# A decoder layer on one core: gates computed with tokens as rows, beta diagonals and the inverse's identity moved from GpSimd to ScalarE

## The edit

The gates' product takes xT as the stationary side, so that it gives tokens as rows: one product per batch and 128 channels, all in one bank. VectorE adds the bias (now broadcast to 100 partitions), ScalarE applies the sigmoid in place into gtok, and TensorE transposes the decays to gT after the first group of k. ScalarE writes the beta diagonals of batches 0 and 1, 16 heads each, and MI; GpSimd writes only those from batch 2 on, once the convolutions of k are done. Two groups instead of four of v are projected ahead of the transposes of k. The second scan stands behind the copies of k.

```diff
@@ -74,7 +74,7 @@
     PIECES, SLOTS, EARLY = 12, 4, 5
     LN_EPS, RMS_EPS, L2_EPS = 1e-5, 1e-6, 1e-6
     SCALE = float(D) ** -0.5
-    V_FIRST = 4
+    V_FIRST = 2
 
     with ExitStack() as stack:
         sems = {}
@@ -171,7 +171,7 @@
         Wq = place(cur, "Wq", [P, KC, D])
         CWv = at("CWv", [P, KC, TAPS, P], cur[0])
         Wv = place(cur, "Wv", [P, KC, D])
-        b_ab = place(cur, "b_ab", [32, 1])
+        b_ab = place(cur, "b_ab", [T, 32])
         b_qkv = place(cur, "b_qkv", [P, 3, KC])
         w_conv = place(cur, "w_conv", [P, 3, KC, TAPS])
         ZR = place(cur, "ZR", [P, ROWS // P * XW // ZPARTS])
@@ -286,7 +286,7 @@
                 for j in parts:
                     sp.dma_start(XGd[j * n:(j + 1) * n, :].rearrange("r d -> (r d)").rearrange("(p x) -> p x", p=P), ZR[:, :]).then_inc(S("rows_zero"), 16)
 
-            sp.wait_ge(S("a_first"), 1)
+            sp.wait_ge(S("a_first"), 2)
             sp.dma_start(Ad.rearrange("b h t -> h b t"), gT[0:H, :, :]).then_inc(S("ad_out"), 16)
             sp.wait_ge(S("zr_set"), 1)
             sp.wait_ge(S("ad_out"), 16)
@@ -421,16 +421,9 @@
                 pool.memset(buf[:, :, :, 2 + T:TP], 0.0).then_inc(S("pads_qv"), 1)
             pool.wait_ge(S("masks"), 3)
             pool.wait_ge(S("gtok_ev"), 1)
-            for b in range(B):
-                if b == 2:
-                    pool.wait_ge(S("pk_pe"), 2 * KC)
-                    pool.wait_ge(S("ad_out"), 16)
-                    pool.wait_ge(S("gtok_pe"), 1)
-                    own(pool.memset(MI[:], 0.0))
-                    for i, s0, w in BLK:
-                        pool.memset(MI[:].rearrange("p s a -> p (s a)")[:, s0:s0 + (T + 1) * (w - 1) + 1:T + 1], 1.0).then_inc(S("mi_one"), 1)
-                if b >= 2:
-                    pool.wait_ge(S("e_done"), b - 1)
+            pool.wait_ge(S("cv_done"), KC)
+            for b in range(2, B):
+                pool.wait_ge(S("e_done"), b - 1)
                 pool.tensor_tensor(DI[b % 2][:], gtok[:, b, H:].unsqueeze(2).broadcast_to([T, H, T]),
                                    ident[0:T, 0:T].unsqueeze(1).broadcast_to([T, H, T]), ALU.mult).then_inc(S("di_done"), 1)
 
@@ -570,28 +563,27 @@
                 last.then_inc(S(sem), 1)
 
             pe.wait_ge(S("small_in"), 16 * 4)
-            for hf in (0, 1):
+            for b in range(B):
                 for k in range(KC):
-                    last = mm(PS[2 + hf][0:32, 0:HALF], Wab[:, k, :], xT[:, k, hf * HB:(hf + 1) * HB, :], k == 0, k == KC - 1)
-                last.then_inc(S("gate_pe"), 1)
+                    last = mm(PS[2][0:T, b * 32:(b + 1) * 32], xT[:, k, b, :], Wab[:, k, :], k == 0, k == KC - 1)
+            last.then_inc(S("gate_pe"), 1)
             pe.wait_ge(S("wk_in"), 16)
             for g in range(2 * KC):
                 if g >= 4:
                     pe.wait_ge(S("pk_ev"), g - 3)
                 project(Wk, g, g % 2, PS[4 + g % 4], "pk_pe")
-                if g == 1:
-                    pe.wait_ge(S("a_first"), 1)
+                if g == 0:
+                    pe.wait_ge(S("gtok_ev"), 1)
                     for b in range(B):
-                        last = pe.transpose(PS[1][0:T, b * 32:(b + 1) * 32], gT[:, b, :], ident[0:32, 0:32])
-                    last.then_inc(S("gtok_pe"), 1)
+                        last = pe.transpose(PS[1 + 2 * (b // HB)][0:H, (b % HB) * T:(b % HB + 1) * T], gtok[:, b, 0:H], ident[0:T, 0:T])
+                    last.then_inc(S("gt_pe"), 1)
 
             def values_and_queries(groups):
                 for g in groups:
                     if g >= 4:
                         pe.wait_ge(S("pj_ev"), g - 3)
                     else:
-                        pe.wait_ge(S("gtok_ev"), 1)
-                        pe.wait_ge(S("gate_act"), 2)
+                        pe.wait_ge(S("a_first"), 2)
                     if g in (0, 8):
                         pe.wait_ge(S("wq_in" if g else "wv_in"), 16)
                     project(Wq if g >= 8 else Wv, g % 8, g % 2, PS[g % 4], "pj_pe")
@@ -837,7 +829,7 @@
         def _(act):
             own = Handoff(act, S("act_own"))
             act.dma_start(Wab[:], WabT.rearrange("(k p) n -> p k n", p=P)).then_inc(S("small_in"), 16)
-            act.dma_start(b_ab[:], bab).then_inc(S("small_in"), 16)
+            act.dma_start(b_ab[:], bab.rearrange("n o -> (n o)").partition_broadcast(T)).then_inc(S("small_in"), 16)
             act.dma_start(b_qkv[:], bqkv).then_inc(S("small_in"), 16)
             act.dma_start(w_conv[:], conv).then_inc(S("small_in"), 16)
             act.wait_ge(S("consts"), 1)
@@ -853,12 +845,19 @@
                     row_evacuated(b - 2)
             row_evacuated(B - 2)
             row_evacuated(B - 1)
+            act.activation(e_one[:], zero_col[:], ACT.Sigmoid)
+            act.wait_ge(S("gate_sum"), 1)
+            own(act.activation(gtok[:], gtok[:], ACT.Sigmoid))
+            act.sem_inc(S("gtok_ev"), 1)
+
+            def beta_diagonal(b, heads):
+                for h in heads:
+                    last = act.activation(DI[b][:, h, :], ident[0:T, 0:T], ACT.Copy, scale=gtok[:, b, H + h:H + h + 1])
+                last.then_inc(S("di_act"), 1)
+
+            beta_diagonal(0, range(H))
             act.wait_ge(S("small_in"), 16 * 4)
             act.wait_ge(S("pads"), 1)
-            for hf in (0, 1):
-                act.wait_ge(S("gate_pe"), hf + 1)
-                act.activation(gT[:, hf * HB:(hf + 1) * HB, :], PS[2 + hf][0:32, 0:HALF].rearrange("p (b t) -> p b t", b=HB),
-                               ACT.Sigmoid, bias=b_ab[:]).then_inc(S("gate_act"), 1)
 
             def silu_of_k(g):
                 c, hf = g // 2, g % 2
@@ -890,10 +889,18 @@
             for c in range(KC):
                 silu_of_k(2 * c)
                 silu_of_k(2 * c + 1)
+                if c == KC - 1:
+                    act.wait_ge(S("ad_out"), 16)
+                    own(act.activation(MI[:].rearrange("p s a -> p (s a)"), zero_col[:].broadcast_to([P, LAST * T]), ACT.Copy))
+                    for i, s0, w in BLK:
+                        act.activation(MI[:].rearrange("p s a -> p (s a)")[:, s0:s0 + (T + 1) * (w - 1) + 1:T + 1], ones[:, 0:w],
+                                       ACT.Copy).then_inc(S("mi_one"), 1)
                 if c >= 1:
                     convolved_k(c - 1)
+                if c in (1, 2):
+                    beta_diagonal(1, range(8 * (c - 1), 8 * c))
+            convolved_k(KC - 1).then_inc(S("post_act"), 1)
             values_and_queries(range(V_FIRST))
-            convolved_k(KC - 1).then_inc(S("post_act"), 1)
             for b in range(B):
                 act.wait_ge(S("k_tok"), b + 1)
                 if b:
@@ -1063,14 +1070,23 @@
                 if b:
                     row_normed(b - 1)
             row_normed(B - 1)
-            dve.wait_ge(S("gate_act"), 2)
-            dve.memset(gT[0:H, :, 0], 0.0).then_inc(S("a_first"), 1)
-
+            dve.memset(gT[0:H, :, 0], 0.0)
             dve.wait_ge(S("small_in"), 16 * 4)
+            dve.wait_ge(S("gate_pe"), 1)
+            tt(gtok[:], PS[2][0:T, 0:B * 32].rearrange("t (b g) -> t b g", b=B), b_ab[:].unsqueeze(1).broadcast_to([T, B, 32]),
+               ALU.add).then_inc(S("gate_sum"), 1)
+            dve.wait_ge(S("gt_pe"), 1)
+            for n in (0, 1):
+                dve.tensor_copy(gT[0:H, n * HB:(n + 1) * HB, 1:T],
+                                PS[1 + 2 * n][0:H, 0:HALF].rearrange("h (b t) -> h b t", b=HB)[:, :, 1:T]).then_inc(S("a_first"), 1)
+
             def decays(b):
                 p, rows = b % 2, EB[b % NE][:]
                 dve.wait_ge(S(f"ab_in{b % NE}"), 16 * (b // NE + 1))
-                dve.wait_ge(S("di_done"), b + 1)
+                if b < 2:
+                    dve.wait_ge(S("di_act"), 2 * b + 1)
+                else:
+                    dve.wait_ge(S("di_done"), b - 1)
                 dve.tensor_tensor_scan(rows, rows, DI[p][:].rearrange("r h t -> r (h t)"), 0.0,
                                        ALU.mult, ALU.add).then_inc(S("e_done"), 1)
 
@@ -1082,15 +1098,12 @@
                     if j < TAPS - 1:
                         own(last)
                 last.then_inc(S("cv_done"), 1)
-                if c == 0:
-                    dve.wait_ge(S("gtok_pe"), 1)
-                    dve.tensor_copy(gtok[:], PS[1][0:T, 0:B * 32].rearrange("t (b g) -> t b g", b=B)).then_inc(S("gtok_ev"), 1)
                 if c == 1:
                     decays(0)
-            decays(1)
             for b in range(B):
                 dve.wait_ge(S("k_pe"), b + 1)
                 dve.tensor_copy(Kt[:, b, :], PS[4 + b % 4][0:T, :]).then_inc(S("k_tok"), 1)
+            decays(1)
             dve.wait_ge(S("kn_act"), 1)
             own(ts(k_nrm[:], k_nrm[:], L2_EPS, None, ALU.add))
             own(dve.reciprocal(k_inv[:], k_nrm[:]))
```

## What the kernel has to compute

```
q = l2norm(conv_silu(silu(x @ Wq.T + bq), conv_q))     # k the same; v without l2norm
a = sigmoid(x @ Wa.T + ba)                             # decay, one per head and token
bgate = sigmoid(x @ Wb.T + bb)                         # beta, one per head and token
def step(S, inp):
    Sk = einsum('bhde,bhe->bhd', S, kt)
    S_new = at * S - at * bt * outer(Sk, kt) + bt * outer(vt, kt)
    ot = einsum('bhd,bhde->bhe', qt, S_new)
return O @ Wo.T + bo
```

## Where the time went without the edit

| what | before |
|---|---|
| median of 3 runs | 976.77 us |
| the profiled execution's own time | 972.64 us |
| its span | 971.0 us |
| busy: TensorE, VectorE, ScalarE, GpSimd | 851.8, 545.3, 344.6, 283.3 us |
| of 37 to 65 us (28 us): TensorE, VectorE, ScalarE, GpSimd busy | 24.65, 26.98, 8.23, 12.96 us |
| of 65 to 73 us (8 us): the same | 6.24, 4.17, 7.31, 2.26 us |
| of 73 to 125 us (52 us): the same | 36.97, 43.74, 7.14, 23.86 us |

### Profiler output for the unedited kernel

One profiled execution on the slowest core, in us unless ns is written; L12 is line 12 of the kernel. 1 busy time (PEld: TensorE's weight loads), 2 busy tenths in 40 slices (PEclk: granted clock), 3 DMA queues, 4 the chain that ended last, 5 costly groups with the idle time before them and its releaser, 6 DMA issues.

```text
span 971.0 us, 15192 instructions
## 1 busy us (share of the span) xinstructions
PE 851.8 (88%) x5664; PEld 656.4 (68%) x5664; DVE 545.3 (56%) x915; ACT 344.6 (35%) x560; POOL 283.3 (29%) x373
## 2 busy tenths in 40 slices
PE   5978689778998899987348899999999999999995
PEld 2554355465555555554147799989989899998984
DVE  5689759743465556645678842652565622246471
ACT  3341131712223322333447631531544411145351
POOL 0233629862212231221320321321322211132220
PEclk9998899957878987788669999999999999999998
DMA  6706879635335644434388961561473811128260
GB/s 201 261 20 132 149 132 386 178 139 160 109 110 169 195 117 139 146 97 147 99 276 288 327 213 33 177 234 33 137 266 117 279 43 33 33 83 281 95 203 14
DMA packets 83363, 151.71 MB, mean 156 GB/s; under 512 B 20526, under 2 KB 53294, under 8 KB 83306
## 3 DMA queue, kind: packets, MB, share of 16 engines
q1 hardware_dynamic: 75914, 135.83, 44.5%
q0 software_dynamic: 5936, 14.95, 4.8%
q10 hardware_dynamic: 1456, 0.18, 0.2%
HBM read 125.49 MB, written 28.33 MB: 158 GB/s over the span
## 4 chain that ended last, share of the span: by engine, by line
PE 63%; DVE 14%; DMA 9%; ACT 7%; issue 4%; ACTq 0%; POOL 0%; SPq 0%; DVEq 0%; POOLq 0%
PE PS L553 58%; DMA ST<-in_GU 6%; DVE GWL L1158 3%; DMA EB<-Ad 3%; ACT GWH L944 2%; DVE BB L1108 2%; PE PS L809 1%; DVE kT L1081 1%; PE PS L740 1%; ACT TR L935 1%; DVE EB L1074 1%; DVE EE L1236 1%; ACT MT L923 1%; DVE nmax L1229 1%; DMA ST<-in_DN 1%
## 5 line engine op out<-in xcount | busy, mean ns | idle before, releaser
L553 PE MATMUL PS<-GWH,XTH 128*128 128x384 f32 (+1 forms) x576 | 189.9, 330 | 12.6 <-DVE XTL L1153 10.3
L553 PE MATMUL PS<-GWH,XTL 128*128 128x384 f32 (+1 forms) x576 | 186.2, 323 | 0.0
L553 PE MATMUL PS<-GWL,XTH 128*128 128x384 f32 (+1 forms) x576 | 185.8, 322 | 0.0
L553 PEld LDWEIGHTS PS<-GWH,XTH 128*128 128x128 f32 x576 | 109.3, 190 | 16.3 <-issue 15.9
L1158 DVE TENSOR_TENSOR GWL<-ST,GWH 128x1536 fp32r<-128x1536 f32 (+1 forms) x64 | 102.1, 1622 | 17.4 <-ACT GWH L944 17.0
L553 PEld LDWEIGHTS PS<-GWL,XTH 128*128 128x128 f32 x576 | 109.3, 190 | 0.4
L553 PEld LDWEIGHTS PS<-GWH,XTL 128*128 128x128 f32 x576 | 109.0, 189 | 0.0
L1293 DVE TENSOR_TENSOR HH<-HH,PS 128x384 f32<-128x384 f32 x72 | 37.3, 518 | 126.8 <-ACT HH L1005 125.5
L1005 ACT ACTIVATE HH<-PS 128x384 f32<-128x384 f32 x72 | 33.2, 461 | 185.0 <-PE PS L553 180.6
L543 POOL DMA_INDIRECT out<-YS,g_idx x18 | 28.3, 1574 | 236.7 <-DVE YS L1304 236.7
L944 ACT ACTIVATE GWH<-ST 128x1536 fp32r<-128x1536 f32 (+1 forms) x64 | 86.8, 1379 | 29.8 <-DMA ST<-in_GU 29.5
(11 more groups left out here) (222 smaller groups left out, 1444.0 us busy)
## 6 DMA issues: line engine op xcount, KB each, us to landing
ST<-in_GU SPq DMA_DIRECT2D x48, 768.0 KB, 6.6
ST<-in_DN SPq DMA_DIRECT2D x24, 768.0 KB, 6.0
XGd<-ZR SPq DMA_DIRECT2D x38, 390.0 KB, 10.8
CT<-in_ctxT SPq DMA_DIRECT2D x8, 1444.0 KB, 7.7
CN<-in_ctx SPq DMA_DIRECT2D x8, 1280.0 KB
ST<-in_GU SPq DMA_DIRECT2D x16, 512.0 KB, 5.3
EB<-Ad SPq DMA_DIRECT2D x8, 625.0 KB
EE<-Ad SPq DMA_DIRECT2D x8, 625.0 KB
```

The source lines that it names most:

```text
L553: return pe.matmul(o, l, r, start=start, stop=stop)
```

## Forecast, written ahead of the run

VectorE was taken to set the pace where the change acts, fed by TensorE's projections of k. The terms 11.5 + 1.7 + 0.5 + 0.5 - 8 - 1.6 = +4.6 us gave 981.4 us, between 972.5 and 983.5.

## Measured

Run time stayed within half a per cent, down by 0.44%.

The kernel after the change took 971.62 us, the median of 20 runs, against 977.07 us (20 runs) for the kernel before, measured beside it. The ratio of the two is 0.9956, with a 95% interval from 0.9936 to 0.9976: faster by 0.44%, some 4.3 us (it is the quotient of the means, 972.61 and 976.93 us; the medians lie 5.45 us apart). The profiled execution took 969.73 us, its span is 968.0 us.

What follows compares the result with a forecast made beforehand.

Steps and rivals of the forecast that it cites:

- the size of the gates' product: Gates at the start, on TensorE: 64 passes at 0.29 us take 18.6 instead of 7.08 us, 11.5 us more on the path.
- The argument for the slow pace: TensorE at the gates: short products do not bring or keep full speed, as a 512-column output product took 905 ns.
- the 11.2 us that I had worked out for a TensorE at full speed: Gates' product, the other case: 64 passes at 0.175 us each if TensorE soon runs at full speed; held less likely.
- the slow passes over Wk: First projections of k behind the gates on TensorE: they start slow, costing 1.7 us on the path.
- the transposes of the gates: TensorE's added transposes of the gates: 0.5 us more on the path.
- VectorE's convolutions would gain 8 us: Second to fourth block of k with one scan: 15.1 us without GpSimd's writes beside them, bringing 8 us.
- moving the second scan behind the copies: VectorE's scan of 3.48 us goes behind the copies of k: 1.6 us gained, as TensorE and ScalarE need part of it.
- ScalarE's writing of the identity: Identity written on ScalarE just ahead of its last activations of k: gives back some 0.5 us.

## Review

### Why the prediction was wrong

The forecast was 981.4 us, slower by 0.5%, in a range from 972.5 to 983.5, with a chance of 0.37 for faster; the kernel took 971.62 us, faster by 0.44%. The main cause of the gain is that VectorE's convolutions of k run without GpSimd's writes beside them, 8.3 us less; the new form of the gates took 6.9 us of it back, half of what I had forecast.

The step that failed is the size of the gates' product. I said that 64 passes with loads of 100 columns would take 18.6 us, because the loads of the router's product (weights Wr) showed 287 ns at the median, and put 11.5 us on the path. They took 10.87 us in all, and the first pass over Wk came 10.68 us after the first gate pass, against 7.00 us before: 3.7 us more. The fault is in how a duration was read. The groups of instructions, loads alone (busy us of the group, then mean ns of one), the gates' in the kernel after, then the router's in the kernel before:

```profile
L546 PEld LDWEIGHTS PS<-Wab,xT 128*100 128x100 f32 x64 | 10.7, 286 | 0.9 <-ACT xT L839 0.9
```

```profile
L553 PEld LDWEIGHTS PS<-Wr,NT 128*100 128x100 f32 x64 | 9.2, 233 | 0.9 <-ACT NT L935 0.9
```

One load takes 286 ns on average, as assumed, but 64 of them keep the engine busy for 10.7 us, 168 ns each: the loads overlap. The router's group said the same to anyone who divides: 9.2 us for 64, 144 ns each, with a mean of 233 ns. The duration of an overlapping instruction isn't its spacing. The argument for the slow pace had the same flaw: the 905 ns of the wide output product are a duration, and its 64 passes kept TensorE busy for 47.1 us, 0.74 us each.

That TensorE would stay at the lower pace through the gates was right all the same. Loads of the same size came 99 ns apart where the pace was high, in the kernel before:

```profile
304.19 0.79 PEld L553 LDWEIGHTS PS<-Wr,NT 128*100 128x100 f32 x8
```

It is also seen in what follows the gates. 400 columns took 0.71 us a pass for the first 8 passes over Wk (5.68 us) and 0.34 us after, the 1.2 and the 2.4 GHz level, although the granted clock of 16 to 37 us reads 1.00. With the old gates the higher level had come before Wk began: the 16 passes over Wk behind them took 5.64 us, 0.35 us each. So the 11.2 us that I had worked out for a TensorE at full speed came close to the 10.87 us by chance, as they came at the low pace. I had put 1.7 us for the slow passes over Wk and 0.5 us for the transposes of the gates; together they came to 2.75 us. In all the new gates put 6.9 us on the path (second block of the convolution at 44.63 instead of 37.70 us, 0.5 us of it from a later start of the gates), not 13.7. The later start goes with the new gates, 18.78 to 19.15 us in all six profiled kernels that have them, 18.31 and 18.36 us in the two with the old; its cause stays open. With the old gates put back and the rest of the change kept, the first scaling of k k' came 6.1 us earlier and the kernel took 964.24 us (4 runs), against 974.82 us for the kernel before timed beside it.

That VectorE's convolutions would gain 8 us held, and it is the main cause of the measured gain: the second to fourth block of the convolution with one scan took 14.9 instead of 23.2 us, 8.3 us less, since GpSimd no longer writes beside them. With the old gates put back the same stretch took 14.9 us too. With all of GpSimd's writes put back in the kernel after, the fourth block took 8.4 us instead of 3.9, the first scaling came 4.4 us later, and the kernel took 978.76 us, by the ratio of the runs 1.0015 of the kernel before (0.9976 to 1.0054). It is 4.4 and not 8.3 us because the gates themselves moved part of these writes: with gtok, the gates with tokens as rows, ready at 30.7 us GpSimd writes the diagonals of batches 0 and 1 before the first block. With only these two given back to GpSimd no change of the time shows (970.08 us).

On this the Trainium skill bears, "SBUF — State Buffer", section "Who interferes with whom": VectorE and GpSimd share a pair of ports, an instruction that takes the pair holds it to its end, and the order of issue decides which of the two is blocked, not the shape of the operation. The traces here agree: the small operation that began 0.36 us behind GpSimd's took 2.53 instead of 0.17 us, the scan that began 0.32 us ahead of it kept 3.48 us and GpSimd's two took 8.64 instead of 5.69 us, and the copies and scalings that read PSUM kept their time.

That moving the second scan behind the copies would bring 1.6 us held (1.65). What was missed is what the later scan releases, a term that the forecast had at nothing. GpSimd starts the diagonals of batch 3 when that scan ends, and now this fell on VectorE's first operation on the norms: 2.4 us lost. With these diagonals held back until the inverse norms stood, the operation took 0.17 us and the first scaling came 2.8 us earlier; with the scan put back ahead of the copies the operation took 0.17 us too, and the first scaling came 0.8 us earlier than in the kernel after.

The 0.5 us for ScalarE's writing of the identity did not show: the last activation of k ended 0.92 us after the last convolution, before it was 0.89 us.

To the first scaling the terms sum to 6.9 - 8.3 - 1.65 + 2.4 = -0.7 us, as measured (73.56 to 72.90), where the forecast had +4.6 us: 6.8 us too much for the gates, 0.5 us for the identity and 0.3 us too little gain of the convolutions, less the 2.4 us that were missed. More of the gain came in the loop over the batches, which I had taken as unchanged. From the first to the last scaling it is 2.0 us, of which 1.0 us is less waiting of the scans for their rows, 0.7 us the last product after a shorter idle time of TensorE, 0.2 us another product that had come late before. The 0.7 us go with the two groups of v moved into the loop, which no run changed alone: the two profiled kernels that project four groups first waited 1.80 and 1.49 us there, the six that project two waited 1.09 us. Why the rows came earlier stays open; the scans waited 6.9 and 7.1 us in the two kernels with the old gates, 4.8 to 5.9 us in the six with the new ones. Also open is the rest of the 4.3 us, beyond the 2.4 us at the first copy of U: the same work behind it lasted 775 to 786 us in different executions, which one profile of each kernel can't resolve. The time of one kernel goes with its granted clock: of 19 runs of the kernel before, timed beside four of the experiments, the four longest (982.3 to 984.5 us) had a mean granted clock of 0.900 to 0.904, the others (969.8 to 977.7 us) of 0.910 to 0.919.

### What to carry to other kernels

Take the cost of a stream of loads or matmuls from the busy time of their group over its count, not from the duration of one. When work leaves an engine that shares a path with the critical one, list also what the change will now start, and on what it falls: a 0.17 us operation became 2.53 us and ate more than the move of a 3.5 us scan had won. A change with several parts deserves a run without each of them: here one part cost 6 us, at the first scaling, of what the others had won.

### What the runs showed of the hardware

What TensorE did before its higher level came differs between the two forms of the gates. In the kernel after, 64 passes of 32 columns followed each other without a gap for 10.87 us, and the 400-column passes behind them took 0.71 us each at first, then 0.34. In the kernel before, 16 passes of 400 columns took 7.08 us, and the passes behind them 0.35 us each from the start. How long the first 8 passes over Wk behind the new gates took varied between executions, 4.41, 4.61, 4.75, 4.84, 5.67 and 5.68 us, although TensorE's instructions are the same up to there. So up to 1.3 us of a mark's difference between two such profiles need not come from the edit.

A write alone on GpSimd disturbs VectorE too: beside the memset of the inverse's identity a multiply by one scalar took 2.66 instead of 0.63 us. Not every operation of VectorE beside GpSimd's diagonals was held up: with GpSimd's writes put back, a reciprocal that began 0.02 us behind them kept its 0.20 us, while the product of two operands behind it took 2.63 instead of 0.17 us.
